# Entry 0's output projection, second norm and routing moved to earlier slots of the attention loop

### What is the reference?

```python
ln = layernorm(layernorm(x))                       # the latents, 512 tokens per entry
q, kv = ln @ Wq, concat([ctx_norm @ Wkv, ln @ Wkv])  # 16 heads
attn = softmax(rmsnorm(q) * scale @ rmsnorm(k).T)
x = x + tanh(g_xattn) * ((attn @ v) @ Wout + bout) # output projection, residual
h = layernorm(x)                                   # the second norm
probs = softmax(h @ router)                        # routing: top 2 of 8
weights, index = top_k(probs, 2); weights = softmax(weights)
y = sum over experts: full_weights * ((silu(h @ gate) * (h @ up)) @ down)
x = x + tanh(g_ffn) * y
```

### What was edited?

The first projection step of entry 0 goes from slot 49 to slot 45; the first two steps stand in slots 45 and 46, the others from slot 48 on (slot 47 makes values in the same PSUM bank, `tv`), so the last of the twelve steps goes from slot 60 to slot 57. The residuals follow two slots behind the second half of each tile, as before: slots 48, 51, 53 and 55 in place of 52, 54, 56 and 58. The second norm's slot goes from 59 to 56, the logits from 63 to 60. The routing's phases 0 to 3 stand in attention slots 61, 62, 63 and 64 in place of 64, 65 and expert slots 0 and 1; ScalarE's two small exponentials move with them. No operation is added or taken away. Two waits are adapted to the bank that is now shared.

```diff
@@ -239,6 +239,7 @@
             need(eng, vf32_ok, QT)
             need(eng, lo_ok, QT + len([m for m in t_at if m < n]))
             need(eng, vlo_ok, len([m for m in v_at if m < n]))
+            need(eng, oTa_ok, len([m for m in TURN_AT if m < n]))
 
 
         W_PARTS = ([(0, 0, 2 * GC)] + [(g, GC, GC) for g in range(1, NG)] + [(1, 0, GC)]
@@ -269,12 +270,13 @@
             return o_ps[G % 2][:, (DH + 1) * q:(DH + 1) * (q + 1)]
 
 
-        OUT_AT = {49 + 2 * t: t for t in range(QT)}
-        NORM_AT = 59
+        NORM_AT = 56
 
         O_ORDER = list(range(2 * QT)) + [2 * QT + 2 * t + h for h in range(2) for t in range(QT)]
-        TURN_AT = {49 + i: i for i in range(3 * QT)}
-        ROUTE_AT = {64: 0, 65: 1}
+
+        TURN_AT = {(45 if i < 2 else 46) + i: i for i in range(3 * QT)}
+        RES_AT = {m + 2: i // 2 for m, i in TURN_AT.items() if i < 2 * QT and i % 2}
+        ROUTE_AT = {NORM_AT + 5 + k: k for k in range(4)}
         HALF = INNER // 2
 
         def turned_o():
@@ -317,7 +319,7 @@
         TURN_X = {2 + t: 3 * QT + t for t in range(QT)}
         RES_X = {4 + t: QT + t for t in range(QT)}
         Z_X, ROWS_X, LOGIT_X = 8, 9, 11
-        ROUTE_X0, ROUTE_X1 = {0: 2, 1: 3}, {11 + k: k for k in range(4)}
+        ROUTE_X1 = {11 + k: k for k in range(4)}
 
         block = ctx.enter_context(nc.Block())
 
@@ -741,8 +743,8 @@
                     act.wait_ge((wg_in, wd_in, wu_in)[i // 4], 16)
                     w, hi, _ = expert_part(i)
                     nc.scalar.copy(hi, w).then_inc(wsp_hi, 1)
-                if n == SLOTS + 1:
-                    route_exp(0, 0)
+                if n - 1 in ROUTE_AT and ROUTE_AT[n - 1] in (0, 2):
+                    route_exp(0, ROUTE_AT[n - 1] // 2)
 
             for n in range(FIRST, LAST):
                 slot(n)
@@ -766,8 +768,6 @@
                     second_z(1)
                 if n == ROWS_X:
                     second_rows(1)
-                if n in ROUTE_X0 and ROUTE_X0[n] == 2:
-                    route_exp(0, 1)
                 if n in ROUTE_X1 and ROUTE_X1[n] in (0, 2):
                     route_exp(1, ROUTE_X1[n] // 2)
 
@@ -1009,8 +1009,8 @@
 
             def slot(n):
                 G, j = head_done(n), s_pair(n)
-                if n - 3 in OUT_AT:
-                    residual(OUT_AT[n - 3])
+                if n in RES_AT:
+                    residual(RES_AT[n])
                 if n - 1 in cs_at:
                     u = cs_at[n - 1]
                     dve.wait_ge(cs_ok, u + 1)
@@ -1056,7 +1056,7 @@
                                                    op1=ALU.subtract).then_inc(vlo_ok, 1)
                 if n == NORM_AT + 3:
                     second_lo(0)
-                if n in OUT_AT and OUT_AT[n] == 0:
+                if n == 45:
                     dve.wait_ge(rest_in, 16 * 3)
                     dve.wait_ge(gate_ok, 1)
                 if n - 1 in SPLIT_AT:
@@ -1087,8 +1087,6 @@
                     nc.vector.tensor_tensor(h, h, scores[n % 2][:, 512:1024], ALU.mult).then_inc(hid_ok, 1)
                 if n == ROWS_X + 1:
                     second_lo(1)
-                if n in ROUTE_X0:
-                    route(0, ROUTE_X0[n])
                 if n in ROUTE_X1:
                     route(1, ROUTE_X1[n])
                 m = n - 3
@@ -1142,9 +1140,11 @@
                 j = O_ORDER[i]
                 if i == 0:
                     pe.wait_ge(o_ok, HG * NG)
-                    need_vlo(pe, QT * UNITS // 2)
+                    need(pe, lo_ok, QT + len(t_at))
                 else:
                     pe.wait_ge(oTa_ok, i)
+                if i == 2:
+                    need_vlo(pe, QT * UNITS // 2)
                 if i == 2 * QT:
                     pe.wait_ge(o_ok, HG * 6)
                 if i == 3 * QT:
```

### Where does the old version spend its time?

One profiled execution on the slowest core, in us unless ns is written; L12 is line 12 of the kernel. 1 busy time (PEld: TensorE's weight loads), 2 busy tenths in 40 slices (PEclk: granted clock), 3 DMA queues, 4 the chain that ended last, 5 costly groups with the idle time before them and its releaser, 6 DMA issues.

```text
span 364.4 us, 9315 instructions
## 1 busy us (share of the span) xinstructions
PE 311.2 (85%) x3618; PEld 192.3 (53%) x3641; DVE 287.7 (79%) x579; ACT 194.7 (53%) x330; POOL 255.8 (70%) x204
## 2 busy tenths in 40 slices
PE   0655676899999999999999999999996999759993
PEld 0332312356555565555565566687874665426562
DVE  3796678688898898888888976945638988889995
ACT  2555444565655656555665645465663436245551
POOL 8698746698888888887987987446862355235652
PEclk9996786899999999999999999999999999999998
DMA  6406101701602504405306239430000000001001
GB/s 174 126 1 153 28 0 24 158 7 24 157 9 54 128 7 95 90 6 127 60 4 153 33 94 202 127 119 3 2 2 0 2 2 0 4 0 31 1 2 30
DMA packets 31470, 20.38 MB, mean 56 GB/s; under 512 B 11650, under 2 KB 30914, under 8 KB 31426
## 3 DMA queue, kind: packets, MB, share of 16 engines
q1 hardware_dynamic: 30482, 19.75, 23.4%
q10 hardware_dynamic: 944, 0.04, 0.2%
HBM read 5.87 MB, written 0.52 MB: 18 GB/s over the span
## 4 chain that ended last, share of the span: by engine, by line
PE 60%; DVE 14%; issue 11%; POOL 8%; ACT 4%; DMA 1%; POOLq 0%; DVEq 0%
PE big L1330 8%; PE big L1331 7%; POOL p_lo L574 7%; PE big L1221 5%; PE o_ps L1196 5%; PE o_ps L1197 5%; PE o_ps L1202 5%; PE tv L1209 4%; PE pj L1173 3%; PE pj L1134 3%; DVE nm_main L877 2%; PE pj L1132 2%; PE tv L1156 1%; PE o_ps L1402 1%; PE tv L1132 1%
## 5 line engine op out<-in xcount | busy, mean ns | idle before, releaser
L546 POOL TENSOR_TENSOR p_lo<-p 128x1024 f16<-128x1024 f32 x64 | 120.7, 1900 | 20.8 <-ACT p L697 20.7
L697 ACT ACTIVATE p<-big 128x1024 f32<-128x1024 f32 x64 | 65.6, 1025 | 57.9 <-PE big L1331 57.9
L877 DVE TENSOR_REDUCE nm_main<-big 128x2 f32<-128x1024 f32 x64 | 78.3, 1223 | 20.5 <-PE big L1221 20.1
L574 POOL TENSOR_TENSOR p_lo<-p,p_lo 128x512 f16<-128x512 f32 x32 | 37.1, 1159 | 47.1 <-ACT p_lo L762 44.8
L452 POOL TENSOR_TENSOR rms_r<-meansq,power 128x8 f32<-128x8 f32 x32 | 52.3, 1638 | 25.3 <-DVE meansq L852 20.9
L1330 PE MATMUL big<-w 128*128 128x512 f16 x128 | 48.7, 381 | 0.8 <-ACT p L697 0.8
L1331 PE MATMUL big<-w 68*128 68x512 f16 x128 | 48.7, 380 | 0.0
L1196 PEld LDWEIGHTS o_ps<-v,p 128*128 128x128 bf16 x512 | 35.6, 99 | 9.2 <-issue 3.9
L1196 PE MATMUL o_ps<-v,p 128*128 128x65 f16 x512 | 40.3, 193 | 0.0
L1197 PE MATMUL o_ps<-v,p 128*128 128x64 f16 x512 | 40.2, 194 | 0.0
L1197 PEld LDWEIGHTS o_ps<-v,p 128*128 128x128 bf16 x512 | 34.1, 97 | 5.4
(11 more groups left out here) (197 smaller groups left out, 744.8 us busy)
## 6 DMA issues: line engine op xcount, KB each, us to landing
w<-hl SPq DMA_DIRECT2D x64, 128.0 KB, 3.5
w<-hl SPq DMA_DIRECT2D x16, 256.0 KB, 3.8
hl<-n_kernel_gating_EDF_dram SPq DMA_DIRECT2D x1, 1024.0 KB, 6.3
hl<-L_ffn_kernel_up_EDF_dram SPq DMA_DIRECT2D x1, 1024.0 KB, 5.6
o_sb<-in_L_xattn_Wkv_dram SPq DMA_DIRECT2D x2, 384.0 KB, 7.0
x_sb<-in_x_dram SPq DMA_DIRECT2D x2, 256.0 KB, 4.4
wout<-in_L_xattn_Wout_dram SPq DMA_DIRECT2D x1, 512.0 KB, 5.2
k1c<-kc_hl SPq DMA_DIRECT2D x32, 8.0 KB, 1.9
```

The costliest lines, as they stand in the source:

```text
L546: nc.gpsimd.tensor_tensor(p_lo[m % NP][:, :], p[m % NP][:, :], p_hi[m % NP], ALU.subtract).then_inc(plo_ok, 1)
L574: nc.gpsimd.tensor_tensor(hid_lo[m % NH], hid[m % NH], hid_hi[m % NH], ALU.subtract).then_inc(hlo_ok, 1)
L697: nc.scalar.activation(p[n % NP][:, :], st_ps, ACT.Exp).then_inc(exp_ok, 1)
L877: nc.vector.tensor_reduce(nm_main[:, u % 2, 2 * c:2 * c + 2, q], s2_ps.rearrange("p (k n) -> p k n", k=2), AX_X, ALU.max, negate=True).the ...
```

### How fast was the old version?

| | before |
|---|---|
| time, median of 3 runs | 366.76 us (366.64 to 366.79) |
| profiled execution: its own time / span | 366.17 / 364.4 us |
| granted TensorE clock, mean over the span | 0.964 of full speed |
| TensorE matmul busy | 311.2 us, 85% |
| VectorE busy | 287.7 us, 79% |
| GpSimd busy | 255.8 us, 70% |
| ScalarE busy | 194.7 us, 53% |
| shares of the chain that ended last | PE 60%, DVE 14%, issue 11%, POOL 8%, ACT 4% |

### Faster or slower?

Slower: a run takes 0.86% more time than it did.

The change makes the kernel slower. In 21 runs of each kernel the median is 369.92 us with the change (367.71 to 372.64) against 366.58 us before (365.10 to 369.56). The ratio is 1.0086, with a 95% interval from 1.0068 to 1.0103. The profiled execution of the change took 368.46 us, with a span of 366.7 us.

A forecast was written before the change was run, and what follows sets the result against it. The prediction took TensorE as the bound through the late attention slots and VectorE at the start of the experts. Its terms summed as 366.76 - 2.4 + 0.6 + 0.3 = 365.3 us, range 363.5 to 367.0 us.

The forecast's parts named there:

- The routing finds room there: Last attention slots: TensorE idle 0.64 of 9 us and VectorE working only 2.63 us, so the moved routing fits.
- The hole of TensorE closes to an estimated 0.8 us: Start of the experts: of TensorE's 3.17 us idle time waiting for gating, 0.8 us stays, a gain of 2.4 us.
- Taking the routing out from between the gating operations gains up to 3.17 us: Expert slots 0 to 2: 3.93 us of routing leaves VectorE's way; gain at most TensorE's 3.17 us idle time.
- 0.6 us for the exchange of scores and exponentials: Late attention: three slots lose their projection step and become bound by the exchange of scores and exponentials, costing 0.6 us.
- 0.3 us for VectorE: Attention slots: residuals 0 and 1 share VectorE with the row maxima and weight splits, costing an estimated 0.3 us.
- the delay that was feared: Slots 48 and 51: residuals make VectorE late with the row maxima and TensorE waits for them; total 367.8 us.
- The counter-case, 367.8 us: Residuals in slots 48 and 51 delay the maxima, routing isn't done at the first gating, the hole stays open: 367.8 us.

### Why was the prediction wrong?

The prediction forecast a gain of about 1.5 us, to 365.3 us; the kernel lost 3.3 us (366.58 to 369.92 us). The main cause: in slots 61 to 64 VectorE's routing waits behind GpSimd's subtractions, so the experts' first gating comes late, TensorE stands still for 3.9 us in one piece, and its granted clock falls from 1.00 to 0.50, which is 2.4 to 1.2 GHz, for the next steps. With 16 spare products put into that hole of TensorE, its clock stayed at 1.00 and the span ended 2.73 us earlier. With GpSimd's subtractions of slots 59 to 63 cut from 1024 to 64 columns the hole shrank to 0.9 us, the clock stayed at 1.00 there, and the kernel took 364.53 us against 366.65 us before; the same cut in the kernel before gave 366.36 us.

**"The routing finds room there", since VectorE worked only 2.63 of 9 us in the last slots. This step failed.** The free time was there, but GpSimd worked in it, and in these traces operations of VectorE with two inputs in SBUF that start during a subtraction end only after it. Three small routing operations took 1.51, 1.27 and 1.90 us; with the subtractions cut they took 0.19 us each. The second and third made the first gating late: with the cut it begins 2.94 us earlier, of which they are 2.79 us. The first, and the last weight split ahead of it (2.12 us, 0.69 us with the cut), cost next to nothing, as VectorE then waits for the routing's exponential on ScalarE, which begins at the same time with and without the cut. Reductions, with one input, kept 0.17 to 0.19 us within a subtraction. The Trainium skill ("SBUF — State Buffer", "Who interferes with whom") has this as a rule: a VectorE instruction with two SBUF inputs contends with a GpSimd instruction that reads SBUF, and one with a single input outside the two-port modes does not. The trace agrees: each of the three small operations ended 0.05 us after the subtraction it met. The trace before had the sign too: in the routing's last phase an operation of 128x4 took 1.07 us beside a subtraction, and 0.16 us with the change.

**The hole of TensorE closes to an estimated 0.8 us. This step failed, by the clock as well.** The estimate itself was near what is left without the collision (0.9 us with the subtractions cut). But idle time was counted as a sum. Before, the waits in this stretch were 1.7, 1.1 and 0.4 us, and the clock stayed at 1.00. With the routing alone put back to its old place they were 1.9, 1.7 and 0.4 us, 4.0 us in all, and the clock stayed at 1.00 too. With the change one wait of 3.9 us came, and the clock was 0.50 from 280 to 284 us. The Trainium skill ("TensorE: Matmul & The Clock Gate", "What's actually happening") names these two levels and has the chip choose between them by how busy TensorE has been lately; the trace agrees, with 0.50 after the hole and 1.00 again from 288 us.

**Taking the routing out from between the gating operations gains up to 3.17 us. This was right as a mechanism.** From the first gating to residual 4 (VectorE's residual in expert slot 4) the kernel before takes 10.03 us. With the routing moved and the clock kept up (TensorE fed) it is 6.83 us, a gain of 3.20 us. At half clock it is 9.54 us: the clock takes 2.71 us of it back. Counted from a common event ahead of the change, residual 4 is thus later by 1.25 us (attention) + 1.91 us (the gating later behind it) - 3.20 us + 2.71 us = 2.67 us.

**The cost of the earlier steps, 0.6 us for the exchange of scores and exponentials + 0.3 us for VectorE = 0.9 us: mis-sized.** The last exponentials of attention begin 1.25 us later. With the routing alone put back the kernel took 368.19 us, and this cost stayed: 1.15 us at the end of the span. Between the common event and the last exponentials TensorE's waits for the exponentials rose from 0.6 to 1.4 us, as forecast. But its waits for VectorE fell from 1.2 us (for normalised outputs) to 0.5 us (for the row maxima, the delay that was feared), so its waits grew by 0.1 us in all. What grew is its busy time ahead of the last exponentials, from 58.18 to 59.35 us. The change puts the router's logits there, 0.89 us in the trace before, where they stood behind the last scores; the prediction had no term for this. With the routing alone put back it is not won back behind attention: from the last exponentials to the first gating that kernel takes 5.90 us, the kernel before 5.91 us. The rest of the added busy time, 0.3 us, was not traced.

**The counter-case, 367.8 us.** It had the right end, the routing not done when the first gating is due, but put it down to residuals delaying the maxima, and it left the clock out; the kernel took 369.92 us.

**What stays open.** Between residuals 4 and 7 another 0.66 us is lost (10.54 to 11.20 us), all of it between 4 and 5 (3.74 to 4.40 us). There VectorE waits 0.82 us for the tanh of the next gating, and before it did not wait. It is lost in every run with the early routing, also with the clock at 1.00, and in none with the late one; what holds that tanh up was not isolated.

### What carries over to other kernels?

Before small operations are put into an engine's free time, look at what the other engines do in that time, and ask which of the delays lies on the path: on VectorE operations of 0.19 us with two inputs in SBUF became ones of up to 1.90 us beside GpSimd's subtractions, and two of three delayed the gating. Look at how TensorE's idle time is cut up and not only at its sum: waits of up to 1.9 us, 4.0 us in all, left its clock alone at the experts' start, and one of 3.9 us cost 2.7 us more. The longest wait is no safe rule either, as the next section shows, so read the granted clock again after the change. And count times from a common event ahead of the change when the clock of an early stage varies from run to run.

### What was not expected of the hardware?

With the change the clock fell a second time, in entry 1's routing (0.57 from 320 to 324 us), though no wait of TensorE from 312 to 334 us is longer than 1.6 us. In the kernel before it stayed at 1.00 from 312 to 332 us with a wait of 2.2 us among others. What decides between these two is not shown.

This fall cost nothing: from the start of that routing's last operation to the end of the span the kernel took 40.83 us, against 40.86 us before, where the clock was 1.00. Two more kernels had such a fall at no cost: the change with TensorE fed (0.66 from 320 to 324 us, 40.79 us) and the kernel before with the cut subtractions (0.50, 40.80 us). In the changed kernel with the cut subtractions the fall came later against the routing, as the granted clock of these windows shows, where TensorE was nearly full:

```profile
320.00:324.00 4.00, 2.58 (x27) 1.00 0.00 0
324.00:328.00 4.00, 3.62 (x19) 0.60 0.00 0
328.00:332.00 4.00, 4.00 (x37) 0.97 0.00 0
```

There the same stretch took 42.35 us, 1.5 us more. So that run's gain of 5.65 us at residual 4 is 4.11 us at the end of its span (157.07 - 152.96 us). That a fall of the clock costs only where TensorE has no idle time to take it up is a reading of these traces; no run isolates it.
